# ScalarE scales the input of the next product, and GpSimd's addition of the bias b2 moves behind its norm work

### What does this kernel compute?

```python
def delta(x, gates_w, gates_b, lr_w, lr_b, out_w, out_b):
    qkv = x @ gates_w + gates_b
    q, k, v = jnp.split(qkv, 3, axis=-1)
    lr = x @ lr_w + lr_b
    k = k / jnp.linalg.norm(k, axis=-1, keepdims=True)
    K = jnp.tril(jnp.einsum('ntc,nsc->nts', k, k), k=-1)
    A = K + jnp.eye(T)
    u = jax.scipy.linalg.solve_triangular(A, v, lower=True)
    score = jnp.einsum('nsk,ntk->nst', q, k)
    y = jnp.einsum('nst,ntv->nsv', score, lr * u)
    return y @ out_w + out_b

def mlp(x, w1, b1, w2, b2):
    return jax.nn.relu(x @ w1 + b1) @ w2 + b2

def attn(x, ...):
    x = x + delta(layernorm(x, dn_g, dn_b), ...)
    return x + mlp(layernorm(x, mn_g, mn_b), w1, b1, w2, b2)

def ffn(x, w_gate, w_up, w_down):        # weights are integers, scaled by 1/127
    h = silu(x @ w_gate.T) * (x @ w_up.T)
    return h @ w_down.T

x = L0_attn_x                            # (32, 512, 256)
x = x + attn(_layernorm(x))
x = x + ffn(_layernorm(x))
```

### What was edited?

ScalarE gets four activations behind its wt of block 3: they compute xh = xt * scale + bias, which GpSimd did with four tensor_scalar. GpSimd's list is put in another order: the low half of xhm now stands right behind the residual addition and waits for the relu's second low half (`h1_lo[1]`) too; the second norm's small operations follow; and the wait for x2, the copy of the shift and the addition of b2 (xa) come last, ahead of the hl work.

```diff
--- before.py
+++ after.py
@@ -1166,6 +1166,14 @@
                         after(act, z_ps[3], i)
                         act.activation(wt[:, 3, :], kx3[:, 3, :], ACT.Identity, scale=kx[:, E_LR + 3:E_LR + 4],
                                        bias=zero4[:, 0:1]).then_inc(w_ev[3], 1)
+                        wait(act, xin, i * 16)
+                        for k in range(CB):
+                            after(act, ht_ps[k], i)
+                        after(act, xhm_lo, i)
+                        for j in range(TB):
+                            op = act.activation(xh[:, j, :], xt[:, j, :], ACT.Identity,
+                                                scale=kx[:, E_S + j:E_S + j + 1], bias=kx[:, E_B + j:E_B + j + 1])
+                        op.then_inc(xhm_done, 1)
                     if mlp:
                         for m in range(CB):
                             act.wait_ge(m1_ps[m], i)
@@ -1456,27 +1464,22 @@
                         pool.wait_ge(xb_done, i)
                         pool.tensor_tensor(xa2[:, :, :], xa[:, :, :], a0[:, :, :], ALU.add).then_inc(xa_done, 1)
                     if att:
+                        if mlp:
+                            pool.wait_ge(h1_lo[1], i)
+                        pool.wait_ge(xhm_hi, i + 1)
+                        pool.tensor_tensor(xhm2[1][:, :, :], xh[:, :, :], xhm2[0][:, :, :].bitcast(F32),
+                                           ALU.subtract).then_inc(xhm_lo, 1)
+                    if mlp:
+                        pool_norm(pool, i, t2_ps, i, mv3, ls3, sc3, l3, mv3_done, ln3_done)
+                    if att:
+                        for j in range(TB):
+                            after(pool, x2_ev[j], i)
+                        pool.wait_ge(kx_in, (i + 1) * 16)
+                        pool.tensor_tensor(shf[:, :], kx[:, E_SH:E_SH + TB], zero4[:, :], ALU.add).then_inc(sh_done, 1)
                         wait(pool, xin, i * 16)
-                        pool.wait_ge(kx_in, (i + 1) * 16)
                         after(pool, xa_done, i)
                         pool.tensor_tensor(xa[:, :, :], xt[:, :, :], b2_bc[:, :].unsqueeze(1).broadcast_to([P, TB, C]),
                                            ALU.add).then_inc(xb_done, 1)
-                        for k in range(CB):
-                            after(pool, ht_ps[k], i)
-                        after(pool, xhm_lo, i)
-                        for j in range(TB):
-                            op = pool.tensor_scalar(xh[:, j, :], xt[:, j, :], kx[:, E_S + j:E_S + j + 1],
-                                                    kx[:, E_B + j:E_B + j + 1], ALU.mult, ALU.add)
-                        op.then_inc(xhm_done, 1)
-                        pool.wait_ge(xhm_hi, i + 1)
-                        pool.tensor_tensor(xhm2[1][:, :, :], xh[:, :, :], xhm2[0][:, :, :].bitcast(F32),
-                                           ALU.subtract).then_inc(xhm_lo, 1)
-                    if mlp:
-                        pool_norm(pool, i, t2_ps, i, mv3, ls3, sc3, l3, mv3_done, ln3_done)
-                    if att:
-                        for j in range(TB):
-                            after(pool, x2_ev[j], i)
-                        pool.tensor_tensor(shf[:, :], kx[:, E_SH:E_SH + TB], zero4[:, :], ALU.add).then_inc(sh_done, 1)
                     if r == 0:
                         wait(pool, inv_out, 32 * m)
                         invert_start(pool, lanes, m)
```

More of the change, by code:

```diff
@@ L1458, in pool_body @@
                     if att:
-                        wait(pool, xin, i * 16)
-                        pool.wait_ge(kx_in, (i + 1) * 16)
-                        after(pool, xa_done, i)
-                        pool.tensor_tensor(xa[:, :, :], xt[:, :, :], b2_bc[:, :].unsqueeze(1).broadcast_to([P, TB, C]),
-                                           ALU.add).then_inc(xb_done, 1)
-                        for k in range(CB):
-                            after(pool, ht_ps[k], i)
-                        after(pool, xhm_lo, i)
-                        for j in range(TB):
-                            op = pool.tensor_scalar(xh[:, j, :], xt[:, j, :], kx[:, E_S + j:E_S + j + 1],
-                                                    kx[:, E_B + j:E_B + j + 1], ALU.mult, ALU.add)
-                        op.then_inc(xhm_done, 1)
+                        if mlp:
+                            pool.wait_ge(h1_lo[1], i)
                         pool.wait_ge(xhm_hi, i + 1)
@@ L1478, in pool_body @@
                             after(pool, x2_ev[j], i)
+                        pool.wait_ge(kx_in, (i + 1) * 16)
                         pool.tensor_tensor(shf[:, :], kx[:, E_SH:E_SH + TB], zero4[:, :], ALU.add).then_inc(sh_done, 1)
+                        wait(pool, xin, i * 16)
+                        after(pool, xa_done, i)
+                        pool.tensor_tensor(xa[:, :, :], xt[:, :, :], b2_bc[:, :].unsqueeze(1).broadcast_to([P, TB, C]),
+                                           ALU.add).then_inc(xb_done, 1)
                     if r == 0:
```

### What did one profiled run look like?

How to read it: one execution, slowest core, us unless ns; L and a number is a source line. 1 busy time by engine, 2 the same in 40 slices (tenths; PEclk the granted TensorE clock), 3 DMA queues, 4 the chain that set the end, 5 groups by cost and what they waited for, 6 DMA issues and landing times.

```text
span 1762.7 us, 31724 instructions
## 1 busy us (share of the span) xinstructions
PE 1661.6 (94%) x11298; PEld 1510.1 (86%) x11298; DVE 1222.9 (69%) x2796; ACT 823.7 (47%) x1754; POOL 895.9 (51%) x1212
## 2 busy tenths in 40 slices
PE   5899999579999999999999999999999999999997
PEld 4899999458888888888888888888888888888886
DVE  4677777237777776777777767777777666666664
ACT  3677777224444444444444444444444444444442
POOL 4456776234555554554444555545545554455551
PEclk8999999789999999999999999999999999999999
DMA  4755565411111121111112311111112111121200
GB/s 116 233 183 190 203 204 201 174 43 44 55 55 55 55 91 55 55 55 55 55 56 64 92 55 55 55 55 55 55 55 79 55 55 55 56 62 63 63 13 25
DMA packets 131700, 145.34 MB, mean 82 GB/s; under 512 B 60885, under 2 KB 113368, under 8 KB 131544
## 3 DMA queue, kind: packets, MB, share of 16 engines
q1 hardware_dynamic: 131544, 143.31, 25.4%
HBM read 82.13 MB, written 61.15 MB: 81 GB/s over the span
## 4 chain that ended last, share of the span: by engine, by line
PE 45%; POOL 19%; issue 8%; DVE 7%; ACT 1%; POOLq 0%; DMA 0%; DVEq 0%; ACTq 0%
PE ps L153 22%; PE ps L1007 14%; POOL xh L1468 5%; POOL xa L1457 4%; POOL xa L1462 4%; PE ps L921 4%; PE ps L938 3%; PE ps L1017 3%; DVE bs L1414 2%; POOL xn L1446 2%; POOL sc L1436 2%; DVE a L1409 2%; DVE wt L1230 1%; POOL sc L1439 1%; PE ps L927 1%
## 5 line engine op out<-in xcount | busy, mean ns | idle before, releaser
L1486 POOL TENSOR_TENSOR hl<-hf,hh 128x512 fp32r<-128x512 f32 x128 | 166.9, 1304 | 401.8 <-ACT hh L1134 401.8
L1017 PE MATMUL ps<-wdT,hh 128*128 128x256 f32 x768 | 204.2, 303 | 0.8 <-ACT sg L1129 0.6
L1017 PE MATMUL ps<-wdT,hl 128*128 128x256 f32 x768 | 187.1, 281 | 2.0 <-DVE hl L1277 2.0
L1134 ACT ACTIVATE hh<-hf 128x512 fp32r<-128x512 f32 x192 | 120.8, 629 | 134.1 <-DVE hf L1272 130.9
L1272 DVE TENSOR_TENSOR hf<-ps,sg 128x512 f32<-128x512 f32 x192 | 132.4, 690 | 66.5 <-PE ps L1007 65.1
L1129 ACT ACTIVATE sg<-ps 128x512 f32<-128x512 f32 x192 | 113.9, 593 | 125.9 <-PE ps L1007 125.7
L1138 ACT ACTIVATE z_hi<-ps 128x256 fp32r<-128x256 f32 x128 | 49.4, 386 | 257.6 <-PE ps L938 257.6
L1007 PE MATMUL ps<-xh3T_hi,wgT 128*128 128x512 f32 x384 | 154.6, 403 | 0.7 <-DVE xh3T_lo L1277 0.7
L1007 PE MATMUL ps<-xh3T_hi,wuT 128*128 128x512 f32 x384 | 152.3, 397 | 0.0
L1007 PE MATMUL ps<-xh3T_lo,wgT 128*128 128x512 f32 x384 | 152.1, 396 | 0.0
L1007 PE MATMUL ps<-xh3T_lo,wuT 128*128 128x512 f32 x384 | 151.9, 396 | 0.0
(11 more groups left out here) (216 smaller groups left out, 5655.7 us busy)
## 6 DMA issues: line engine op xcount, KB each, us to landing
gg_scratch<-gg SPq DMA_DIRECT2D x32, 640.0 KB, 3.3
gg<-gg_scratch SPq DMA_DIRECT2D x32, 640.0 KB, 3.9
kx_scratch<-kx SPq DMA_DIRECT2D x32, 522.0 KB, 2.7
kx<-kx_scratch SPq DMA_DIRECT2D x32, 522.0 KB, 3.6
xk<-in_L_attn_x_dram SPq DMA_DIRECT2D x32, 512.0 KB, 4.2
xt<-in_L_attn_x_dram SPq DMA_DIRECT2D x32, 512.0 KB, 4.7
out_dram<-ot SPq DMA_DIRECT2D x32, 512.0 KB, 2.9
low_scratch<-gg SPq DMA_DIRECT2D x128, 16.0 KB, 1.5
```

Source lines behind the costliest of these rows:

```text
L1017: mm = pe.matmul(ps[:, (FG, FU)[j // 2], (j % 2) * C:(j % 2 + 1) * C], part[:, h, blk(j)], wdT[:, h, :], start=(h == 0 and part is hh), st ...
L1134: act.activation(hh[:, h, :], hf[:, h % 2, :], ACT.Copy).then_inc(hh_ev[h], 1)
L1486: pool.tensor_tensor(hl[:, h, :], hf[:, h % 2, :], hh[:, h, :].bitcast(F32), ALU.subtract).then_inc(hl_ev[h], 1)
```

### What were the times without the change?

| what | value |
|---|---|
| median of three runs | 1763.86 us |
| the profiled execution's own time | 1764.44 us |
| span in its profile | 1762.7 us |
| TensorE (PE) busy | 1661.6 us, 94% |
| VectorE (DVE) busy | 1222.9 us, 69% |
| ScalarE (ACT) busy | 823.7 us, 47% |
| GpSimd (POOL) busy | 895.9 us, 51% |
| 870 to 1300 us: PE, DVE, ACT, POOL busy of 430 us | 421.0, 320.9, 187.3, 220.8 us |
| GpSimd's xh, L1468 | 128 instructions, 99.2 us, 788 ns each |
| chain that ended last: POOL xh L1468, xa L1457, xa L1462 | 5%, 4%, 4% of the span |

### What was expected?

TensorE was taken as the limit, busy 98% from 870 to 1300 us. Saving 0.85 us a sequence over 31 sequences gives 26 us (19 us by the wait alone), the moved addition costing nothing: forecast 1740 us, range 1733 to 1751.

### Did it help?

Slower: a run takes 1.4% more time than it did.

The changed kernel takes 1786.09 us (median of four runs, 1783.44 to 1793.43) against 1762.76 us (four runs, 1761.41 to 1764.37). The ratio is 1.0139, 95% interval 1.0104 to 1.0174: slower by 1.4%. The forecast was 1740 us.

A forecast was written before the change was run, and what follows sets the result against it.

The forecast's parts named there:

- the wait that goes: TensorE's 0.58 us wait for wt of block 2 goes once ScalarE scales xh; with the restart 0.85 us a sequence.
- room for four activations: Behind its own wt ScalarE has 2.82 us of idle time; four activations would take at most 2.4 us.
- 0.27 us around it: TensorE's restart: matmul pair 0.59 us instead of 0.70 without a wait, starting 0.16 us before the preceding matmul ends.
- nearly all of TensorE's waiting: In the repeating part, one wait per sequence for VectorE's wt: 17.5 us in 28 sequences, 0.63 us each.
- The step that failed: GpSimd's addition of b2 (2.39 us) moves to 8 us of GpSimd idle time before its hl work, costing nothing.
- The rival: Moved addition and VectorE's xn scaling exclude each other: about 1797 us; held unlikely, chance of slower 0.06.
- the late work: Under exclusion, TensorE's transposes would come 1 us later in each sequence.
- with one input from SBUF: Other VectorE work of this kind kept its length beside GpSimd's additions, so exclusion was held unlikely.
- no such pair side by side: The trace was said to hold no case of VectorE's xn scaling running beside GpSimd's addition; no size given.

### Why was the prediction wrong?

**The main cause: GpSimd's moved addition shuts VectorE's scaling of xn out while it runs.** xn is the scaled input of the gate and up products; VectorE makes it in two pairs of `tensor_scalar` (L1263). The moved addition of b2 (128x1024, 2.4 to 2.5 us) starts 0.10 us after the first pair, and that pair takes 2.78 us and not 0.73. VectorE's next work is wt of block 0, an operand of TensorE's next product, and TensorE then waits 1.41 us for it. The changed kernel took 1786.09 us and the kernel before 1762.76 us. With the same late addition held back until xn was done the kernel took 1739.24 us; with the late addition and nothing else changed, 1796.46 us; with the scaling on ScalarE alone, 1737.82 us; and with an addition of the same shape that nobody reads put at the late place into that last kernel, 1773.73 us. The Trainium skill, "SBUF — State Buffer", section "Who interferes with whom", states it as an exclusive lock: VectorE and GpSimd share a pair of ports, `tensor_scalar` can enter a mode that takes it, and whoever issues first holds it for the whole instruction while the other waits. The traces agree on the exclusion: the pair is lengthened by 1.72 us beside an addition of 1.89 us and by 2.05 us beside one of 2.52 us. On who was first they don't decide: by the recorded starts VectorE's first xn was 0.09 us ahead of GpSimd's addition in the kernel with the addition moved alone, and yet was held to 2.61 us. That it is the ports, and which mode VectorE was in, no run here shows.

**What was right: the wait that goes.** In the kernel before TensorE waited in each sequence for wt of block 2, because VectorE's cast of xh ahead of it waited 0.92 us for GpSimd. The prediction said that ScalarE has room for four activations, that VectorE's cast starts 0.92 us earlier, and that TensorE gets back 0.58 us of waiting and 0.27 us around it, 0.85 us in each sequence. Measured with the scaling on ScalarE and the addition left where it was: 0.90 us per iteration (42.90 to 42.00) and 1737.82 us, against a forecast of 1740. The activations took 2.07 us, with 0.84 us of idle time left behind them. The prediction called this wait nearly all of TensorE's waiting; from 500 to 1700 us it was 17.5 us, beside 6.9 us for VectorE's z_lo, which the changed kernel keeps (6.7 us).

**The same exclusion already stood in the kernel before, and in both directions.** Its trace, with VectorE's low half of the relu (h_lo, both inputs in SBUF) and GpSimd's addition of b2 and three of the four scalings of xh behind it:

```profile
908.49 2.39 POOL L1462 TENSOR_TENSOR xa<-xt,b_bc 128x1024 f32<-128x1024 f32 x1 [0.17 <-POOL xa L1457]
909.48 1.94 DVE L1277 TENSOR_TENSOR h_lo<-hf,h_hi 128x512 fp32r<-128x512 f32 x1 [0.20 <-ACT hf L1173]
910.86 1.00 POOL L1468 TENSOR_SCALAR xh<-xt,kx 128x256 f32<-128x256 f32 x1
911.84 0.55 POOL L1468 TENSOR_SCALAR xh<-xt,kx 128x256 f32<-128x256 f32 x1
912.37 1.06 POOL L1468 TENSOR_SCALAR xh<-xt,kx 128x256 f32<-128x256 f32 x1
912.39 0.70 DVE L1277 TENSOR_TENSOR h_lo<-hf,h_hi 128x512 fp32r<-128x512 f32 x1
```

The changed kernel, with no addition there:

```profile
919.27 0.69 DVE L1285 TENSOR_TENSOR h_lo<-hf,h_hi 128x512 fp32r<-128x512 f32 x1 [0.20 <-ACT hf L1181]
```

So the kernel before held VectorE up beside this very addition in nearly every sequence, 1.94 us in place of 0.69; it cost nothing there, as VectorE still had 0.62 us of idle time behind it. And GpSimd's four scalings took 1.00, 0.55, 1.06 and 0.56 us: the two long ones ran beside the two h_lo, and are longer than the others by 0.95 us together, about the 0.92 us for which VectorE's cast then waited. That these 0.95 us made the wait is read from the times; no run takes them away alone.

**The step that failed: the addition of b2 "moves to a time when GpSimd is idle for 8 us before its hl work, so it should cost nothing".** GpSimd was idle there, VectorE was not, and the term put at nothing measured 1.56 us a sequence. The overlap costs 1.56 us per iteration against the 0.90 us gained, so each is longer by 0.66 us, and 31 of them make 20.5 us of the 23.3 us between the two medians.

**The rival was named, and the reason to set it aside was bad.** The prediction gave the exclusion as the strongest way to a slower kernel, with 1797 us (measured 1786.09: it took the net loss per sequence for 1 us, and that was 0.66 us). It had the late work wrong: it named TensorE's transposes of xn, and the traces show the wait at the product with wt, 38.6 us in 26 waits from 500 to 1700 us, against 1.1 us in one wait for xn. And it held the exclusion unlikely, with a chance of 0.06 for slower, since VectorE's other work "with one input from SBUF" kept its length beside GpSimd's additions. That other work was of other kinds: wt and x2 take their second input from PSUM, and the statistics (`bn_stats`) read one tensor and kept their 0.4 us beside GpSimd's subtraction, so the number of inputs from SBUF doesn't tell; only the same operation does. The prediction also said that the trace holds no such pair side by side. It held none of xn beside an addition, but it held xn beside other GpSimd work: twice in the kernel before, near 707 and 1050 us, GpSimd clears a tile of 1024 elements behind the same norm work, and there xn is lengthened.

A timeline of the first of these two places, and all the durations of xn in that trace (minimum, median, maximum in ns):

```profile
706.59 1.52 DVE L1255 TENSOR_SCALAR xn<-x,sc 128x256 f32<-128x256 f32 x2
...
706.67 0.95 POOL L164 MEMSET inv<- 128x1024 f32 x1
```

```profile
L1255 DVE TENSOR_SCALAR xn<-x,sc x128: 400/407/1179, 406.4 to 1734.7; 128x256 f32<-128x256 f32 x128
```

The pair took 1.52 us beside a memset of 0.95 us, and the longest xn 1179 ns, with a median of 407. Both stood in the trace of the kernel before and price the overlap: 0.79 us of delay for 0.95 us of GpSimd, 0.16 us less, hence as an estimate some 2.2 us for an addition of 2.4 us (measured 2.05 to 2.21 us). They come from the very VectorE operation that was at risk.

**The load of xt was no part of it.** The next load of the input xt waits for the addition of b2, which now ends some 12 us later in the iteration (20.4 us behind ScalarE's copy at L1161, 8.1 before). But it waits for VectorE's a0 too, which comes later, and is issued 38.7 us behind that copy, where it was 38.0 us before: the shift is about the 0.66 us by which the iteration is longer. With the addition later still the kernel took 1739.24 us.

### What carries over to other kernels?

Before work moves to a place where GpSimd is idle, list what VectorE runs there, and look in the trace for the same VectorE operation beside any GpSimd one: a group whose maximum is far above its median is the sign. When an overlap with VectorE can't be ruled out, tie the start of the moved work to the end of VectorE's critical operation; here one more wait turned 1786.09 us into 1739.24 us. And split a change of two parts before judging it: one part alone gave 1737.82 us, and the other alone 1796.46 us.

### What was not expected of the hardware?

- A `tensor_scalar` of VectorE on 128x256 float32, SBUF to SBUF, with two per-partition scalars, didn't run beside GpSimd's work, and its duration gave no hint of it: its 0.40 us for 256 elements is close to the 0.42 us of z_lo, a difference of two tensors of 256, while the casts in the same trace need 0.14 us for 256 elements more (0.69 us for 1024, 0.55 us for 768).
- The GpSimd work need not read anything: a memset of 0.95 us made the pair of xn 0.79 us longer.
- The exclusion holds GpSimd up as well: its scaling of 256 elements took 0.55 us, and 1.00 and 1.06 us beside VectorE's h_lo in the kernel before.
- GpSimd's addition of 1024 elements took 1.89 us with both inputs the same broadcast row of 256, and 2.39 us with two different tensors.
